# Rounding tokens and hidden rows in one go, with norms and copies on ScalarE and the subtraction of row maxima on GpSimd

**Profiler page.** How to read it: one execution, slowest core, us unless ns; L and a number is a source line. 1 busy time by engine, 2 the same in 40 slices (tenths; PEclk the granted TensorE clock), 3 DMA queues, 4 the chain that set the end, 5 groups by cost and what they waited for, 6 DMA issues and landing times. The chain is left out here.

```text
span 1856.4 us, 45488 instructions; the slowest of 8 cores (1838.7 to 1856.4 us)
## 1 busy us (share of the span) xinstructions
PE 1614.1 (87%) x17925; PEld 927.6 (50%) x17925; DVE 1406.2 (76%) x2222; ACT 1358.3 (73%) x2571; POOL 636.7 (34%) x1010
## 2 busy tenths in 40 slices
PE   4599999999999996578787779569999999999996
PEld 2122222222222224456665667446777777777775
DVE  4899999999999954688863636257767788788772
ACT  3189999999999996446553444236778899898995
POOL 1011001111101100123222413247667777777771
PEclk8599999999999998799998989778889999999998
DMA  6300010000000003000001120020100111010000
GB/s 201 99 1 2 1 37 2 2 13 25 2 1 2 2 2 99 5 1 1 1 1 24 45 45 1 21 60 2 38 14 14 39 25 39 25 42 22 2 2 8
DMA packets 60227, 44.87 MB, mean 24 GB/s; under 512 B 26212, under 2 KB 55336, under 8 KB 59248
## 3 DMA queue, kind: packets, MB, share of 16 engines
q1 hardware_dynamic: 58432, 41.18, 8.0%
q10 hardware_dynamic: 1584, 0.79, 0.2%
HBM read 33.76 MB, written 8.19 MB: 23 GB/s over the span
## 5 line engine op out<-in xcount | busy, mean ns | idle before, releaser
L874 DVE TENSOR_REDUCE fa_mxb<-fa_pM 128x2 f32<-128x1024 f32 x512 | 587.6, 1218 | 18.2 <-PE fa_pM L754 18.1
L862 ACT ACTIVATE fa_pexp<-fa_pS 128x512 f32<-128x512 f32 x1024 | 543.2, 599 | 33.7 <-PE fa_pS L792 19.5
L804 PE MATMUL fa_pO<-fa_pexp,A_vst 128*32 128x256 f32 x4096 | 330.8, 391 | 8.0 <-ACT fa_oS L854 5.8
L754 PE MATMUL fa_pM<-A_kst,A_qst 51*128 51x512 bf16 x1024 | 256.5, 396 | 30.6 <-DVE fa_mxb L874 19.1
L792 PE MATMUL fa_pS<-A_qst,A_kst 51*128 51x512 bf16 x1024 | 277.2, 386 | 1.7 <-ACT A_qst L842 1.7
L693 POOL CAST fa_mpart<-fa_mx 128x4 bf16<-128x4 f32 x64 | 12.4, 193 | 518.5 <-DVE fa_mx L878 518.5
L2430 POOL TENSOR_TENSOR D_qc<-D_qc,D_qs 128x256 f32<-128x256 f32 x256 | 178.2, 728 | 5.9 <-DVE D_ss L2332 5.7
L792 PEld LDWEIGHTS fa_pS<-A_qst,A_kst 51*128 51x128 bf16 x1024 | 69.1, 93 | 218.2 <-ACT fa_pexp L862 172.7
L804 PEld LDWEIGHTS fa_pO<-fa_pexp,A_vst 128*32 128x32 f32 x4096 | 84.2, 108 | 177.8 <-issue 115.4
L2057 PE MATMUL D_pj<-D_wqk,D_xs 128*128 128x512 f32 x256 | 144.8, 656 | 4.1 <-DVE D_ss L2332 1.8
L2465 POOL TENSOR_TENSOR D_qn<-D_qc,D_rn 128x512 f32<-128x512 f32 x128 | 129.5, 1043 | 0.2 <-POOL D_qc L2430 0.2
(11 more groups left out here) (308 smaller groups left out, 3183.9 us busy)
## 6 DMA issues: line engine op xcount, KB each, us to landing
stack_parts<-A_parts SPq DMA_DIRECT2D x24, 256.0 KB, 3.5
D_wqk<-L_ffn_Wqkv SPq DMA_DIRECT2D x6, 1024.0 KB, 6.8
D_wv<-L_ffn_Wqkv SPq DMA_DIRECT2D x6, 512.0 KB, 7.1
D_wo<-L_ffn_Wo SPq DMA_DIRECT2D x6, 512.0 KB, 4.0
A_qst<-stack_parts SPq DMA_DIRECT2D x12, 192.0 KB
A_kst<-stack_parts SPq DMA_DIRECT2D x12, 192.0 KB
D_w<-L_ffn_W SPq DMA_DIRECT2D x6, 341.0 KB
reorder<-Y SPq DMA_DIRECT2D x12, 128.0 KB, 1.8
```

The lines of the kernel that those rows point to most:

```text
L754: last = nc.tensor.matmul(pair_bank(i)[:, r, :], qst[rows, gi % 2, jj, q0:q0 + P], kst[rows, gi % 2, jj, kb * 512:(kb + 1) * 512], start=T ...
L804: last = nc.tensor.matmul(pO[32 * j:32 * j + 32, cols], vst[:, n // NQ % 2, kt, j, :], pe_[:, kt % 2, j, cols], start=(kt == 0 and half == ...
L862: nc.scalar.activation(pe_[:, kt % 2, j, :], score_bank(place["scores", n, kt, j]), ACT.Exp, scale=float(HD0) ** -0.5).then_inc(e_sb, 1)
L874: nc.vector.tensor_reduce(mxb[:, qt, 2 * jj:2 * jj + 2, kb], pair_bank(i), AX.X, ALU.max).then_inc(max_sb, 1)
```

**Timings so far.**

| what | value |
| --- | --- |
| time, median of 3 runs | 1843.54 us (1842.39 to 1856.63) |
| the profiled execution: its own time | 1858.23 us |
| its span, slowest core | 1856.4 us |
| cores, spans | 1838.7 to 1856.4 us |
| PE, DVE, ACT, POOL busy, whole span | 87%, 76%, 73%, 34% |
| 875.1 to 904.0 us, inside the pass: PE, DVE, ACT, POOL busy | 22.94, 24.02, 15.53, 7.28 us of 28.9 |

**Computes.**

```python
def fp4_quant_dequant(x):               # BLOCK = 16, along the last dimension
    xb = x.reshape(..., x.shape[-1] // BLOCK, BLOCK)
    scale = jnp.maximum(jnp.max(jnp.abs(xb), axis=-1, keepdims=True) / 6.0, 1e-12)
    xn = xb / scale
    idx = jnp.searchsorted(_MID, jnp.abs(xn))
    return (_GRID[idx] * jnp.sign(xn) * scale).reshape(x.shape)

def fp4_linear(x, w):
    return jnp.einsum('bsk,nk->bsn', fp4_quant_dequant(x), fp4_quant_dequant(w))

def _L0_ffn_ref(x, w_gate, w_up, w_down):
    h = jax.nn.silu(fp4_linear(x, w_gate)) * fp4_linear(x, w_up)      # 352 wide
    return fp4_linear(h, w_down)

def _mha(x, wqs, wks, wvs, pw, pb, g, b):      # 16 heads, windows of 32 rows
    scores = jnp.einsum('mhqk,mhsk->mhqs', q, k) / jnp.sqrt(dk)
    attn = jax.nn.softmax(scores, axis=-1)
    out = jnp.einsum('mhqs,mhsv->mhqv', attn, v) - v
    out = out.transpose(0, 2, 1, 3).reshape(m, l, h * dv) @ pw + pb
    return _layernorm(out + x, g, b)

x = x + _L0_ffn_ref(_layernorm(x), ...)
x = x + _L1_attn_ref(_layernorm(x), ...)
```

**Patch.** The tokens of chunk r and the hidden rows of chunk r-1 now lie side by side in one buffer (44 blocks of 16 hidden values and 16 blocks of tokens, 704 and 256 elements for each partition), and each step of the rounding is one instruction over all 960. The norms are one ScalarE activation for each tile, of the row times its root plus its offset, with the offset computed as minus the mean (VectorE) times the root (ScalarE). The copy of the turned rows goes to ScalarE, and the subtraction of row maxima goes to GpSimd. The helpers take a slice `at` in place of a number of blocks. The core of the diff:

```diff
...
+        HB, ALL = CT * NBH, CT * (NBH + NBX)
+        buf = {n: kf.sb(n, [P, ALL, FB]) for n in ("ab", "lev", "up", "sg", "ax", "hx", "q")}
+        buf.update({n: kf.sb(n, [P, ALL]) for n in ("bm", "sc", "rc")})
...
+        def rounds(r):
+
+            return slice(0 if r else HB, ALL if r < NCH else HB)
+
+        def hidden_rows(name, i):
+            return buf[name][:, i * NBH:(i + 1) * NBH, :].rearrange("p n b -> p (n b)")
+
+        def token_rows(name, i):
+            return buf[name][:, HB + i * NBX:HB + (i + 1) * NBX, :].rearrange("p n b -> p (n b)")
...
+                pe.wait_ge(rounded, upto(c + 1))
...
+                pe.wait_ge(rounded, upto(c))
...
-                act.wait_ge(n_in, upto(c - 1))
-                nc.scalar.activation(rs_x[:, :], sd_x[:, :], ACT.Exp, scale=-0.5).then_inc(rooted_x, 1)
+                nc.scalar.activation(rs_x[:, :], sd_x[:, :], ACT.Exp, scale=-0.5)
+                act.drain()
+                for i in range(CT):
+                    nc.scalar.activation(at_x[:, i:i + 1], le_x[:, i:i + 1], ACT.Copy, scale=rs_x[:, i:i + 1])
+                act.drain()
+                act.wait_ge(scale_out, upto(c - 1))
+                for i in range(CT):
+                    last = nc.scalar.activation(token_rows("hx", i), X[:, c * CT + i, :], ACT.Identity,
+                                                scale=rs_x[:, i:i + 1], bias=at_x[:, i:i + 1])
+                last.then_inc(n_in, 1)
+                act.drain()
...
-                act.wait_ge(normed, upto(c - 1))
-                nc.scalar.activation(rs_n[:, :], sd_n[:, :], ACT.Exp, scale=-0.5).then_inc(rooted_n, 1)
+                nc.scalar.activation(rs_n[:, :], sd_n[:, :], ACT.Exp, scale=-0.5)
+                act.drain()
+                for i in range(CT):
+                    nc.scalar.activation(at_n[:, i:i + 1], le_n[:, i:i + 1], ACT.Copy, scale=rs_n[:, i:i + 1])
+                act.drain()
+                for i in range(CT):
+                    last = nc.scalar.activation(E[:, c * CT + i, :], X[:, c * CT + i, :], ACT.Identity,
+                                                scale=rs_n[:, i:i + 1], bias=at_n[:, i:i + 1])
+                last.then_inc(normed, 1)
...
-            def signs_of_x(c):
-                act.wait_ge(n_in, upto(c))
-                act.wait_ge(xq_sb, upto(c - 1))
-                nc.scalar.activation(axx[:, :, :], blocks(xn[:, :, :]), ACT.Abs).then_inc(absed_x, 1)
-                nc.scalar.activation(sgx[:, :, :], blocks(xn[:, :, :]), ACT.Sign).then_inc(signs_x, 1)
-
-            def signs_of_h(c):
-                act.wait_ge(h_sb, upto(c, CT))
-                act.wait_ge(hq_sb, upto(c - 1))
-                nc.scalar.activation(ax[:, :, :], blocks(h[:, :, :]), ACT.Abs).then_inc(absed_h, 1)
-                nc.scalar.activation(sg[:, :, :], blocks(h[:, :, :]), ACT.Sign).then_inc(signs_h, 1)
+            def x_copy(t):
+                act.wait_ge(x_T, upto(t))
+                act.wait_ge(scored, upto(t - 3))
+                nc.scalar.copy(xs[:, t % 3, :], x_bank).then_inc(x_s, 1)
+
+            def sizes_and_signs(r):
+                act.wait_ge(h_sb, upto(r - 1, CT))
+                act.wait_ge(rounded, upto(r - 1))
+                at = rounds(r)
+                nc.scalar.activation(buf["ax"][:, at, :], buf["hx"][:, at, :], ACT.Abs).then_inc(absed, 1)
+                nc.scalar.activation(buf["sg"][:, at, :], buf["hx"][:, at, :], ACT.Sign).then_inc(signs, 1)
...
             nc.scalar.preload_act_table_set("natural_log_exp_and_others")
             root_x(0)
+            sizes_and_signs(0)
             for t, even, odd in slots():
                 one, two = has(t - 1, NT), has(t - 2, NT)
...
                 if has(odd, NCH):
-                    signs_of_h(odd)
+                    sizes_and_signs(odd + 1)
+                if odd < 0 and has(t + 1, NT):
+                    x_copy(t + 1)
...
-                if has(even, NCH):
-                    signs_of_x(even)
...
                 if one:
                     probabilities(t - 1)
+                if odd >= 0 and has(t + 1, NT):
+                    x_copy(t + 1)
                 if has(even - 1, NCH):
...
+            def sign_scales(r):
+                at = rounds(r)
+                pool.wait_ge(signs, upto(r))
+                pool.wait_ge(scale_out, upto(r))
+                nc.gpsimd.tensor_tensor(out=buf["sg"][:, at, :], in0=buf["sg"][:, at, :],
+                                        in1=bcast(buf["sc"][:, at], FB), op=ALU.mult).then_inc(signed, 1)
+
+            def shift(t):
+                pool.wait_ge(maximal, upto(t))
+                nc.gpsimd.tensor_tensor(out=heads(z[:, :]), in0=heads(z[:, :]), in1=bcast(mx[:, :], W),
+                                        op=ALU.subtract).then_inc(shifted, 1)
+
+            sign_scales(0)
             for t, even, odd in slots():
                 if has(t - 2, NT):
                     probabilities(t - 2)
                 if has(t - 3, NT):
                     bias(t - 3)
-                if has(even, NCH):
-                    signed(even, signs_x, scale_x, signed_x, sgx, CT * NBX)
+                if has(t - 1, NT):
+                    shift(t - 1)
                 if has(odd, NCH):
-                    signed(odd, signs_h, scale_h, signed_h, sg, CT * NBH)
+                    sign_scales(odd + 1)
...
-            def tokens_norm(c):
-                dve.wait_ge(rooted_x, upto(c))
-                dve.wait_ge(signs_x, upto(c - 1))
-                for i in range(CT):
-                    last = nc.vector.tensor_scalar(xn[:, i, :], X[:, c * CT + i, :], mv_x[:, i, 0:1], rs_x[:, i:i + 1],
-                                                   ALU.subtract, ALU.mult)
-                last.then_inc(n_in, 1)
-
-            def quantise_tokens(c):
+                moments(nc, dve, st_x, mv_x, X[:, c * CT:(c + 1) * CT, :], CT)
                 dve.drain()
-                fp4_scales(nc, dve, blocks(xn[:, :, :]), CT * NBX, buf, scale_x)
-                dve.wait_ge(absed_x, upto(c))
-                fp4_spread(nc, dve, axx[:, :, :], CT * NBX, buf)
-                fp4_join(nc, dve, CT * NBX, buf)
-                dve.wait_ge(signed_x, upto(c))
-                dve.wait_ge(xq_ps, upto(c - 1))
-                nc.vector.tensor_tensor(out=blocks(xq[:, :, :]), in0=buf["lev"][:, 0:CT * NBX, :],
-                                        in1=sgx[:, :, :], op=ALU.mult).then_inc(xq_sb, 1)
-                dve.drain()
+                nc.vector.tensor_scalar(le_x[:, :], mv_x[:, :, 0], -1.0, None, ALU.mult).then_inc(moments_x, 1)
...
-                fp4_scales(nc, dve, blocks(h[:, :, :]), CT * NBH, buf, scale_h)
-
-            def spread_hidden(c):
-                dve.wait_ge(absed_h, upto(c))
-                fp4_spread(nc, dve, ax[:, :, :], CT * NBH, buf)
-
-            def quantise_hidden(c):
-                fp4_join(nc, dve, CT * NBH, buf)
-                dve.wait_ge(signed_h, upto(c))
-                dve.wait_ge(hq_ps, upto(c - 1, CT))
-                nc.vector.tensor_tensor(out=blocks(hq[:, :, :]), in0=buf["lev"][:, :, :],
-                                        in1=sg[:, :, :], op=ALU.mult).then_inc(hq_sb, 1)
+
+            def scales(r):
+                if r < NCH:
+                    dve.wait_ge(n_in, upto(r))
+                at = rounds(r)
+                fp4_scales(nc, dve, buf["hx"][:, at, :], at, buf, scale_out)
+
+            def spread(r):
+                dve.wait_ge(absed, upto(r))
+                fp4_spread(nc, dve, buf["ax"][:, rounds(r), :], rounds(r), buf)
+
+            def quantised(r):
+                at = rounds(r)
+                fp4_join(nc, dve, at, buf)
+                dve.wait_ge(signed, upto(r))
+                dve.wait_ge(hq_ps, upto(r - 2, CT))
+                dve.wait_ge(xq_ps, upto(r - 1))
+                nc.vector.tensor_tensor(out=buf["q"][:, at, :], in0=buf["lev"][:, at, :],
+                                        in1=buf["sg"][:, at, :], op=ALU.mult).then_inc(rounded, 1)
                 dve.drain()
...
-                moments(nc, dve, st_n, mv_n, x, CT).then_inc(moments_n, 1)
-
-            def rows_norm(c):
-                dve.wait_ge(rooted_n, upto(c))
-                for i in range(CT):
-                    last = nc.vector.tensor_scalar(E[:, c * CT + i, :], X[:, c * CT + i, :], mv_n[:, i, 0:1],
-                                                   rs_n[:, i:i + 1], ALU.subtract, ALU.mult)
-                last.then_inc(normed, 1)
-
-            def x_copy(t):
-                dve.wait_ge(x_T, upto(t))
-                dve.wait_ge(scored, upto(t - 3))
-                nc.vector.tensor_copy(xs[:, t % 3, :], x_bank).then_inc(x_s, 1)
+                moments(nc, dve, st_n, mv_n, x, CT)
+                dve.drain()
+                nc.vector.tensor_scalar(le_n[:, :], mv_n[:, :, 0], -1.0, None, ALU.mult).then_inc(moments_n, 1)
             def maximum(t):
                 dve.wait_ge(scored, upto(t))
```

(113 more changed lines are left out.)

**Forecast.** One serial loop through the engines, not VectorE's total, was taken to bound the pass: +2.7 +1.5 -2.5 +0, about +1.7 us a turn, 12 us in seven turns, giving 1854 us, 8 in 10 between 1830 and 1872.

**Outcome.** Change in run time: +0.96%.

The kernel after takes 1864.97 us (median); the kernel before, run beside it, 1845.8 us. The ratio is 1.0096, 95% interval 1.0069 to 1.0123: slower by about 18 us, where 1854 us had been forecast as likeliest and 1872 us was the upper end. The medians take in every run, the ratio only those in which neither die was slowed by a lower clock.

The account below looks back on a forecast made before the run.

Parts of the forecast that it names:

- VectorE's total is not what bounds the pass: Fused pass: one serial loop through the engines bounds it, eight chunks, seven turns of 28.8 us each on average.
- The rival: Fused pass: VectorE's load counts, 4 us a turn less, 28 us, 1815 us; faster by over 1% was given 0.20.
- The cost of the merged width: Rounding in the serial half: seven operations go from 704 to 960 elements, with the scales some 2.7 us a turn more.
- the scales: VectorE's scale operations of the rounding, counted with seven wide operations of about 0.27 us each in some 2.7 us a turn.
- What the moved work gives: Serial half: norms, subtraction and one copy leave, 2.5 us a turn less, against 1.5 us more of exposed ScalarE work.
- a later exponential: ScalarE, odd tile: norms and copies add about 2 us ahead of the exponential the next sums await, 1.5 us exposed.
- the row norms: VectorE, serial half: two row norms leave for ScalarE, 1.5 us a turn less.
- the moves compensate the merging: Serial half: 2.5 us a turn taken out against +2.7 us of width and +1.5 us on ScalarE, about +1.7 us.

**Why the prediction was right, and which of its terms were off.**

The fused pass is a loop of eight chunks, seven turns. A turn has two parts: from the gating product (the product of gates and ups on VectorE) to the end of the rounding, and from there to the next gating product. The forecast was 1.7 us a turn more, 12 us in all, with 1854 us as likeliest and 1830 to 1872 us as the range; 1865 us lies within it.

**The main cause.** The change made the kernel slower by 1.0% (ratio 1.0096) because it put the rounding of the tokens, which had lain where VectorE would otherwise wait, into the part of the loop where VectorE, and ahead of the attention's sums ScalarE too, is what everything waits for. Two comparisons show it from both sides. With the tokens left out of the merged rounding, all else as the change has it, the part from the gating product to the end of the rounding fell from 19.97 to 17.92 us and the seven turns of the pass from 221.0 us to 204.7 us on one core; on the eight cores they became 12 to 16 us shorter. In the other part the same work costs nothing: at full clock it took 13.18 us both with the tokens' rounding in it (the kernel before, with norms, copies and subtraction moved) and without it (the run just named), though VectorE was busy for 9.74 us in the first and 5.32 us in the second. With the tokens' rounding taken off VectorE in the kernel before, its time did not move either (ratio 1.0010, 0.9970 to 1.0051).

**That VectorE's total is not what bounds the pass.** This step held. From 730 to 960 us VectorE was busy 180.6 us before and 141.7 us after, and the pass became longer by 19.5 us. The rival, that less load makes the kernel faster by 28 us, was wrong for that reason: the half of the loop that lost most of the load, from the end of the rounding to the next gating product, runs through TensorE and ScalarE and went from 13.33 to 13.17 us at full clock.

**The cost of the merged width.** 2.7 us a turn was forecast; the run with the tokens left out gave back 2.05 us. The forecast counted seven operations at 0.27 us each, and the scales. Eight operations grew behind the attention's sums, but only four of them by 0.27 us and the other four by 0.11 to 0.13 us, 1.6 us together. Ahead of the sums VectorE waits for ScalarE's exponential as soon as the tokens are gone, so the growth of the scales does not count there; what counts is that ScalarE's sizes and signs, which stand ahead of the exponential, grew by 0.43 us.

**What the moved work gives.** This is the term that was furthest off. It was forecast as 1.0 us a turn gained: 2.5 us of norms, subtraction and copy taken off VectorE, less 1.5 us of a later exponential. The moves alone, made in the kernel before, cost 0.58 us a turn (17.32 to 17.90 us), with the whole time unmoved within its interval (1.0019, 0.9982 to 1.0057). VectorE had less to do and then waited 1.55 us for the exponential, which stood behind four norms, their offsets, the sizes and signs and two output copies in ScalarE's order. Work taken from VectorE there is worth nothing beyond the moment at which ScalarE is ready. Of the 1.5 us counted for the row norms, moreover, most was no work: a pair took 1.68 us while GpSimd worked on the signs and 0.60 us with GpSimd idle, in the run with the merging alone.

**That the moves compensate the merging.** They do, but little. With the merging alone and everything else left on VectorE the kernel's ratio was 1.0097 and the part from gating product to rounding took 20.33 us, against 19.97 us with the moves. So the moves are worth 0.36 us a turn where VectorE's work is longer, and cost 0.58 us where it is not. The 2.65 us a turn by which that part grew can be put together in either order: 0.58 us for the moves and then 2.05 us for the width, or 3.01 us for the merging and then 0.36 us back for the moves.

The forecast had the width too dear and the moves too good. These two errors have opposite signs, so that the sum, 12 us against 19.5, is nearer than its worst term; that much of it is luck.

**What the prediction did not have.** A part of the 19.4 us of the seven turns (core 5) is TensorE's clock. In the last five turns of after the part from rounding to gating product took 14.8 us three times and 13.2 us twice; in those of before it took 14.9 us once and 13.3 us four times. That makes 2.5 us. Another 13.4 us is the part from gating product to rounding in the same five turns, and 3.5 us lie in the first two turns, where the pass fills and which were not taken apart. Why the clock falls more often after the change was not settled. The turns of after wait longer for VectorE, but the kernel before without its tokens' rounding had the lower clock in all five of these turns, with its other part as short as before (17.3 us), and in after the down product ran slowly behind 2.25 us of idle TensorE in one turn and at full speed behind 2.26 us in the next.

**Two limits that end together.** After the change, ScalarE's exponential and VectorE's own work ended within 0.04 us of each other, just ahead of the next sums. Starting GpSimd's scaling of signs later took 1.5 us off the last scale operation and left the part at 19.97 us. With the exponential put ahead of the output copies as well, it fell to 18.84 to 19.17 us. The pass as a whole gained only 2.7 us, since the next part ran at the lower clock in each of the last five turns.

**What to carry to other kernels.**

Before two small operations are merged into one, look at where each of them stands in the loop: fixed costs saved inside a wait are worth nothing, and width added to the part that everything waits for is paid, here 2.05 us a turn for a saving that showed nowhere. Before work is moved off the busiest engine, look up when the other engine on which its next wait depends is ready, as that is the most that the move can give. Where times of whole runs scatter by half a per cent, compare the length of a turn in the traces: at the full clock the steady turns of the kernel before repeated within 0.04 us.

**What the runs showed of the hardware.**

A VectorE operation on 60 elements that took 0.19 us alone took 1.48 to 1.83 us beside GpSimd's scaling of the signs (core 2 of the kernel after). It ended 0.05 us after GpSimd's operation did, both times: 857.13 + 1.48 = 858.61 us against 856.74 + 1.82 = 858.56 us, and 891.53 + 1.83 = 893.36 us against 891.49 + 1.82 = 893.31 us. Both ends fit an operation that did not run slowly but waited until GpSimd had finished. The Trainium skill, page "SBUF — State Buffer", section "SBUF: two separate sides", says that GpSimd shares a port pair with VectorE operations in a two-port mode or with two SBUF inputs, that whichever starts first holds it for the whole instruction, and that "the other fully blocks"; the trace agrees in the times, with these 0.05 us, and no run here shows the mode of the operation.

TensorE's clock fell inside a pass in which TensorE was busy 70% of the time (161.8 of 230 us). The down product in the kernel after (timeline of TensorE, idle time in brackets), two turns of core 2 and then two of core 5:

```profile
841.12 1.60 PE L1261 MATMUL fp_pF<-fp_wd,fp_hqT 128*128 128x128 f32 x12 [2.26 <-ACT fp_hqT L1368]
...
874.24 2.83 PE L1261 MATMUL fp_pF<-fp_wd,fp_hqT 128*128 128x128 f32 x12 [3.42 <-ACT fp_hqT L1368]
...
873.83 2.91 PE L1261 MATMUL fp_pF<-fp_wd,fp_hqT 128*128 128x128 f32 x12 [2.25 <-ACT fp_hqT L1368]
...
908.61 1.60 PE L1261 MATMUL fp_pF<-fp_wd,fp_hqT 128*128 128x128 f32 x12 [2.26 <-ACT fp_hqT L1368]
```

On core 2 the same twelve matmuls took 1.60 us at a granted clock of 1.00, that is 2.4 GHz, and 2.83 us where the profile grants 0.52 of it, near 1.2 GHz. The Trainium skill, page "TensorE: Matmul & The Clock Gate", section "What's actually happening", has the clock at one of two levels by how busy TensorE has been of late; the two durations agree with two levels. The last idle time alone does not tell which one is granted: on core 5 it was 2.25 us ahead of the slow product and 2.26 us ahead of the fast one, in the kernel before 2.89 us at this place left the clock at 1.00, and in the kernel before without its tokens' rounding 2.90 us preceded a product of 2.93 us and 2.89 us, one turn later, one of 1.62 us.
